# Perceiver block, key loop: whole-tile normalisation, one fp32 transpose of z, and both halves of G from split products on three tiles of four

## The chip, the cores and the metric

The kernel runs on one core of a Trainium2 chip. The metric is the device time of one execution in microseconds (us); lower is better. The core's engines, as the profile names them: PE (TensorE, matrix products; PEld is its weight loading), DVE (VectorE), ACT (ScalarE), POOL (GpSimd) and SP (SyncE, which only issues DMAs here). Each engine works through its own list of instructions in order, and the lists are tied together by semaphores that this kernel sets by hand.

## What is computed

A cross-attention block without a softmax, followed by a small self-attention and a feed-forward block on 64 tokens. Only the cross-attention's key side is touched by the change. Its reference, cut:

```python
Kn = _layernorm(K, ln1_g, ln1_b)          # K: 6272 context rows of 128
k = _split_heads(Kn @ wk, B, Nk)          # 16 heads of 64: 1024 columns
v = _split_heads(Vn @ wv, B, Nk)
kn = _l2norm(k)                           # each head of each row to length 1
attn = einsum('bhqd,bhkd->bhqk', qn, kn)
out = einsum('bhqk,bhkd->bhqd', attn, v)
```

Nothing nonlinear stands between the keys and the values, so the kernel first sums G = z^T kn over all rows (z is the layer-normalised context, 128 columns; kn the normalised keys, 1024 columns), and applies the values' weights and the queries to G afterwards.

## The kernel before

The 6272 context rows are 49 tiles of 128 rows. Tile 0 leads; then come 12 groups of 4 tiles, written as six bodies of two groups (the first and the last body are unrolled with extra work for queries and weights between, the four in the middle are a hardware loop). All engines run the same sequence of steps, one step for each tile s; the place of a step is its number in its group, 0 to 3, and at a step's place the engines also do the share of the *next* group's preparation that the code assigns to it.

For a tile s, in order of data:

- **z**: `stats`/`aggregate` (DVE) give mean and variance, `group_std` (ACT) the root for four tiles at once, `rstd` (DVE) its inverse, `z_shift` (POOL) two tiny operations, `make_z` (ACT, two tiles at place 0 and two at place 1) writes z of the next group. z is split into z_hi + z_lo, both in fp32r (a rounded format in which a product takes PE less time than in fp32): `z_high` on POOL or an ACT copy, `z_low` on POOL, in halves of a group.
- **zT**: at place 3, `transposes_split` (PE) transposes the four z_hi and the four z_lo tiles of the next group, in fp32r; `zT_out` (ACT) copies both results out of PSUM. It stands at ACT's place 2, so ACT waits there for PE.
- **keys** (PE): three fp32r products for each half of 512 columns into one of two PSUM buffers k_ps. keys(s) waits until the keys of tile s-2 have been normalised, half by half.
- **normalisation**, by halves of 512 columns: `square` (ACT, two instructions), `head_sums` (DVE, a reduction to 8 sums), `norm` (ACT, square root of 8 numbers), `inverse` (DVE), `normalise` (DVE, PSUM times inverse into kn). Each half's instruction starts as soon as that half is there. Between them stand DVE's stats and aggregates and ACT's make_z, as fillers.
- **G**: kn's upper half is split, `kn_high` (ACT copy, tile s-1 in step s) and `kn_low` (POOL subtraction). `add_g` (PE, two tiles behind keys) adds the lower half as one exact fp32 product (two matmul instructions, L947) and the upper half as three fp32r products (L952, L953, L955). Tiles 0 to 4 and the last tile add both halves exactly (L947, L958).

The order of ACT's step s, for instance, is (L585 to L604): group_std at place 0; square(s) twice; kn_high(s-1); norm half 0; one make_z; norm half 1; one make_z; at place 1 the copy of z_hi; at place 2 zT_out. After the 49 tiles a chain of small products finishes the block.

## Time and profile before

| | us |
|---|---|
| three runs, median (lowest to highest) | 203.18 (201.98 to 203.43) |
| span of the profiled execution | 200.7 |
| PE busy / PE weight load busy | 192.7 / 129.3 |
| DVE busy | 166.5 |
| ACT busy | 142.6 |
| POOL busy | 97.4 |

The profiled execution has its span as its own time; the runs' median stands 2.5 us above it. Busy time is the union of an engine's instructions. A matmul's end is modelled, so two consecutive matmuls overlap in the rows and their cost is read from start to start. On DVE and ACT, too, an instruction begins up to about 0.1 us before the one ahead of it has ended: what one costs in a full queue is the distance of the starts, and what a waiting engine sees is the end. Both are used below.

### The profile page before, as it was taken

Reading aid. Unit: us, or ns where it says so; the run is one execution under the profiler, and the core shown is the slowest. Engines: PE = TensorE matmul, PEld = TensorE weight load, DVE = VectorE, ACT = ScalarE, POOL = GpSimd, SP = SyncE. Lnnn points to the kernel's source line nnn. Section 1 sums busy time; section 2 is a strip of 40 time slices with the busy share of each in tenths; the row PEclk is TensorE's granted clock in tenths of the full one; section 3 lists DMA queues with packets and bytes.
Section 4 is the critical chain, followed back from the end, with each engine's and each line's share of the span. In section 5 each row is a group of like instructions: output and inputs, shape, how many; then the busy total and the mean of one; then the engine's idle time right before and its main releaser. Section 6 shows DMA issues by size and latency. Waiting matters only on the chain.

```text
span 200.7 us, 3302 instructions
## 1 busy us (share of the span) xinstructions
PE 192.7 (96%) x818; PEld 129.3 (64%) x818; DVE 166.5 (83%) x469; ACT 142.6 (71%) x363; POOL 97.4 (49%) x138
## 2 busy tenths in 40 slices
PE   7499999999999999999999999999999999999984
PEld 2265556767667676676766767667665677775533
DVE  2799999999898998989989899898888996422571
ACT  2587878888897888978889788897896765403000
POOL 3105708986484664846648466484764443010020
PEclk9999999999999999999999999999999999999999
DMA  5969200101001010010100101000000000000000
GB/s 178 375 202 292 60 5 3 49 0 54 0 12 47 0 52 0 9 44 0 52 0 11 42 0 52 0 0 0 0 0 0 0 3 0 0 0 0 3 2 7
DMA packets 5882, 7.78 MB, mean 39 GB/s; under 512 B 488, under 2 KB 3432, under 8 KB 5872
## 3 DMA queue, kind: packets, MB, share of 16 engines
q1 hardware_dynamic: 5216, 5.74, 9.9%
q10 hardware_dynamic: 512, 1.08, 1.5%
q0 software_dynamic: 144, 0.85, 1.1%
q8 instruction: 4, 0.07, 0.1%
q14 instruction: 6, 0.05, 0.1%
HBM read 7.64 MB, written 0.03 MB: 38 GB/s over the span
## 4 chain that ended last, share of the span: by engine, by line
PE 92%; DVE 3%; DMA 2%; issue 0%; SPq 0%; POOL 0%; POOLq 0%; ACT 0%
PE ps L947 21%; PE ps L936 12%; PE ps L937 11%; PE ps L938 11%; PE ps L953 5%; PE ps L955 5%; PE ps L952 5%; PE ps L964 4%; PE ps L919 4%; PE ps L958 3%; DMA ctx_s<-in_ctx 2%; PE ps L987 1%; PE ps L1069 1%; PE ps L1086 1%; PE ps L1076 1%; PE ps L998 1%
## 5 line engine op out<-in xcount | busy, mean ns | idle before, releaser
L378 POOL TENSOR_TENSOR kn_lo<-kn,kn_hi 128x512 fp32r<-128x512 f32 x43 | 55.5, 1290 | 45.7 <-ACT kn_hi L500 45.7
L678 DVE TENSOR_REDUCE n<-k_sq 128x8 f32<-128x512 f32 x98 | 63.1, 678 | 10.3 <-ACT k_sq L517 10.0
L694 DVE SCALAR_TENSOR_TENSOR kn<-rinv,ps 128x512 f32<-128x512 f32 x98 | 66.8, 681 | 0.9
L517 ACT ACTIVATE k_sq<-ps 128x512 f32<-128x512 f32 x98 | 56.9, 596 | 10.8 <-PE ps L938 7.5
L947 PE MATMUL ps<-kn,z 128*128 128x512 f32 x98 | 50.1, 593 | 0.0
L936 PE MATMUL ps<-wk_lo,zT_hi 128*128 128x512 f32 x98 | 42.3, 431 | 0.0
L937 PE MATMUL ps<-wk_hi,zT_lo 128*128 128x512 f32 x98 | 38.8, 396 | 0.0
L938 PE MATMUL ps<-wk_hi,zT_hi 128*128 128x512 f32 x98 | 38.7, 395 | 0.0
L952 PE MATMUL ps<-kn_hi,z_lo 128*128 128x512 f32 x43 | 34.2, 796 | 0.0
L500 ACT ACTIVATE kn_hi<-kn 128x512 fp32r<-128x512 f32 x43 | 26.8, 623 | 0.0
L522 ACT ACTIVATE nrm<-n 128x8 f32<-128x8 f32 x98 | 19.8, 202 | 8.7 <-DVE n L678 8.0
L509 ACT ACTIVATE z<-ctx_s,ln_c,ln_r 128x128 f32<-128x128 f32 x49 | 23.6, 483 | 0.7 <-DVE ln_c L665 0.6
L936 PEld LDWEIGHTS ps<-wk_lo,zT_hi 128*128 128x128 f32 x98 | 18.4, 188 | 6.3 <-issue 2.8
L937 PEld LDWEIGHTS ps<-wk_hi,zT_lo 128*128 128x128 f32 x98 | 18.5, 189 | 4.7 <-issue 1.2
L938 PEld LDWEIGHTS ps<-wk_hi,zT_hi 128*128 128x128 f32 x98 | 18.5, 188 | 4.4
L947 PEld LDWEIGHTS ps<-kn,z 128*128 128x128 f32 x98 | 18.3, 188 | 4.5
L686 DVE RECIPROCAL rinv<-nrm 128x8 f32<-128x8 f32 x98 | 19.1, 196 | 0.0
L372 POOL TENSOR_TENSOR z_lo<-z,z_hi 128x256 fp32r<-128x256 f32 x22 | 16.1, 731 | 3.7 <-ACT z_hi L599 1.9
L953 PE MATMUL ps<-kn_hi,z_hi 128*128 128x512 f32 x43 | 17.0, 396 | 0.0
L955 PE MATMUL ps<-kn_lo,z_hi 128*128 128x512 f32 x43 | 17.0, 396 | 0.0
L964 PE MATMUL ps<-zeros 128*128 128x512 bf16 x49 | 13.6, 416 | 1.3 <-DVE zeros L701 1.3
L953 PEld LDWEIGHTS ps<-kn_hi,z_hi 128*128 128x128 f32 x43 | 8.2, 190 | 10.3 <-issue 10.3
(162 smaller groups left out, 198.3 us busy)
## 6 DMA issues: line engine op xcount, KB each, us to landing
ctx_s<-in_ctx SPq DMA_DIRECT2D x12, 256.0 KB, 2.7
row<-in_rows POOLq DMA_DIRECT2D x1, 832.0 KB, 7.3
wk_s<-in_wk ACTq DMA_DIRECT2D x2, 256.0 KB, 3.5
wq_s<-in_wq ACTq DMA_DIRECT2D x1, 512.0 KB, 6.6
w_s<-in_w SPq DMA_DIRECT2D x2, 256.0 KB, 6.4
fc_q<-in_fc SPq DMA_DIRECT2D x2, 256.0 KB, 7.9
wv_s<-in_wv SPq DMA_DIRECT2D x1, 512.0 KB, 5.0
wo_s<-in_wo SPq DMA_DIRECT2D x1, 512.0 KB
```

What stands on the lines that cost most here:

```text
L378: nc.gpsimd.tensor_tensor(kn_lo[:, buf, :], kn[:, buf, HALF:INNER], kn_hi[:, buf, :].bitcast(F32), ALU.subtract).then_inc(kn_lo_ready, 1)
L500: nc.scalar.activation(kn_hi[:, buf, :], kn[:, buf, HALF:INNER], ACT.Copy).then_inc(kn_hi_ready, 1)
L517: nc.scalar.activation(k_sq[:, buf, half * HALF:(half + 1) * HALF], k_ps[buf][:, half, :], ACT.Square).then_inc(sq_ready, 1)
L678: nc.vector.tensor_reduce(n2[:, buf, half * HH:(half + 1) * HH], heads(k_sq[:, sq, :])[:, half * HH:(half + 1) * HH, :], AX_X, ALU.add).th ...
L694: nc.vector.scalar_tensor_tensor(heads(kn[:, buf, :])[:, h, :], rinv[:, buf, h].unsqueeze(2).broadcast_to([P, HH, XD]), 1.0 / TINY, k_ps[k ...
L936: mm(o, hi, wk_lo[:, c], start=True, stop=False)
L937: mm(o, lo, wk_hi[:, c], start=False, stop=False)
L938: mm(o, hi, wk_hi[:, c], start=False, stop=True).then_inc(k_ready, 1)
L947: last = mm(lower, z[:, slot, place, :], kn[:, buf, 0:HALF], start=first, stop=final)
L952: mm(upper, z_lo[:, slot, place, :], kn_hi[:, buf, :], start=False, stop=False)
L953: mm(upper, z_hi[:, slot, place, :], kn_hi[:, buf, :], start=False, stop=False)
L955: last = mm(upper, z_hi[:, slot, place, :], kn_lo[:, buf, :], start=False, stop=False)
```

## The change

Per part (s a tile, j its step in the body of eight; "place" is j mod 4):

- The eight fp32r transposes of a group become four fp32 transposes of z itself, into one PSUM bank. ACT copies the result once (zT_hi), and DVE subtracts (`zT_low`, 512 columns, at place 2, behind normalise). ident_r, zT_lo_ps and the second ACT copy go.
- z_hi and z_lo are now made on POOL alone, four tiles in one instruction each (`z_split`), at place 0 of the group's own first step; the ACT copy of z_hi at place 1 goes.
- `z_shift` on POOL goes; DVE does rstd and the two tiny operations (`z_scalars`) at place 3, one step earlier than before; group_std moves from place 0 to place 3.
- kn_hi and kn_lo have 1024 columns. On tiles whose place is not 0 (from tile 6 to tile 44, `split_from`) kn_high and kn_low work on all 1024 columns, and both halves of G are three fp32r products; tiles at place 0, and 45 to 47, keep the exact lower half.
- `add_g` becomes `add_high` (tile s-2) and `add_low` (tile s-3, one step later than before), with new counters; make_z waits for z_added (add_high done) rather than for g_added.
- head_sums, norm, inverse and normalise take a whole tile (16 heads, 1024 columns) in one instruction; squares stay two instructions. keys(s) waits for the whole of tile s-2's normalisation.
- Before the loop, head_sums(0) comes after the statistics of group 1, and zT_high/zT_low of group 0's last three tiles come behind norm(0) and normalise(0), now whole.

```diff
+        def split_from(j, last):
+            full = j % GROUP != 0 and not (last and (ITERS - 1) * BODY + 1 + j > LAST_FULL)
+            return 0 if full else HALF
...
 # POOL
+            def z_split(slot, group):
+                nc.gpsimd.tensor_scalar(z_hi[:, slot, :, :], z[:, slot, :, :], 1.0, 0.0, ALU.mult,
                                         ALU.add).then_inc(z_hi_ready, 1)
+                pool.wait_ge(z_hi_ready, group)
+                nc.gpsimd.tensor_tensor(z_lo[:, slot, :, :], z[:, slot, :, :], z_hi[:, slot, :, :].bitcast(F32),
                                         ALU.subtract).then_inc(z_lo_ready, 1)
...
+                    if place == 0 and not (first and j == 0):
+                        z_split(slot, i * 2 + j // GROUP)
+                    if place == 3 and not (last and j > GROUP):
+                        z_whole(i * 2 + (j // GROUP + 1))
                     if not first or j > GROUP:
-                        kn_low(s - 1, j % KN)
+                        kn_low(s - 1, j % KN, split_from((j - 1) % BODY, last and j > 0))
...
 # ACT, one step
-                    if place == 0 and prepare:
-                        group_std(slot, GROUP, group)
+                    if place == 3 and not last:
+                        group_std(1 - slot, GROUP, group + 1)
                     square(s, (1 + j) % 2)
                     if not first or j > GROUP:
-                        kn_high(s - 1, j % KN)
-                    norm(s, (1 + j) % KN, 0)
+                        kn_high(s - 1, j % KN, split_from((j - 1) % BODY, last and j > 0))
+                    norm(s, (1 + j) % KN)
                     if place in (0, 1) and prepare:
-                        make_z(slot, range(2 * place, 2 * place + 1), group)
-                    norm(s, (1 + j) % KN, 1)
-                    if place in (0, 1) and prepare:
-                        make_z(slot, range(2 * place + 1, 2 * place + 2), group)
-                    if place == 1 and prepare:
-                        act.wait_ge(z_ready, group * GROUP + (GROUP + 1))
-                        nc.scalar.activation(z_hi[:, slot, 2:GROUP, :], z[:, slot, 2:GROUP, :],
-                                             ACT.Copy).then_inc(z_hi2_ready, 1)
+                        make_z(slot, range(2 * place, 2 * place + 2), group)
                     if place == 2 and prepare:
-                        zT_out(slot, group + 3)
+                        zT_high(slot, group + 3)
...
 # DVE
+            def head_sums(s, sq, buf):
+                dve.wait_ge(sq_ready, s * 2 + 2)
+                nc.vector.tensor_reduce(n2[:, buf, :], heads(k_sq[:, sq, :]), AX_X, ALU.add).then_inc(n2_ready, 1)
...
+                    head_sums(s, (1 + j) % 2, (1 + j) % KN)
+                    if not last:
+                        if place == 0:
+                            dve.wait_ge(ctx_in[1 - slot], i * 16 + 32)
+                        if place < 2:
+                            stats(1 - slot, range(2 * place, 2 * place + 2))
+                        if place == 2:
+                            aggregate(1 - slot, range(GROUP))
+                        if place == 3:
+                            z_scalars(1 - slot, GROUP, group + 1)
+                    inverse(s, (1 + j) % KN)
+                    normalise(s, (1 + j) % 2, (1 + j) % KN)
+                    if place == 2 and prepare:
+                        zT_low(slot, group + 3)
...
 # PE
+            def add_high(s, buf, slot, place, at, group):
+                pe.wait_ge(kn_ready, s + 1)
+                if at:
+                    o, c = g_half(0)
+                    mm(o, z[:, slot, place, :], kn[:, buf, c], start=False, stop=False)
+                pe.wait_ge(kn_hi_ready, s - (FIRST_SPLIT - 1))
+                pe.wait_ge(z_lo_ready, group)
+                for half in range(at // HALF, 2):
+                    o, c = g_half(half)
+                    mm(o, z_lo[:, slot, place, :], kn_hi[:, buf, c], start=False, stop=False)
+                    last = mm(o, z_hi[:, slot, place, :], kn_hi[:, buf, c], start=False, stop=False)
+                last.then_inc(z_added, 1)
+
+            def add_low(s, buf, slot, place, at):
+                pe.wait_ge(kn_lo_ready, s - (FIRST_SPLIT - 1))
+                for half in range(at // HALF, 2):
+                    o, c = g_half(half)
+                    last = mm(o, z_hi[:, slot, place, :], kn_lo[:, buf, c], start=False, stop=False)
                 last.then_inc(g_added, 1)
...
-                        transposes_split(where(j + GROUP)[0], group * 2 + 2)
+                        transposes(where(j + GROUP)[0], group * GROUP + (2 * GROUP + 1))
```

## Rows read from the trace of the kernel before

**Rows 1.** Busy by stretch: length, PE, PEld, DVE, ACT, POOL busy, PE clock, DMA.

```profile
84.00:100.00 16.00, 16.00 (x72) 11.53 (x71) 15.28 (x43) 13.66 (x36) 9.77 (x12) 1.00 0.12 33
...
180.00:200.00 20.00, 16.59 (x86) 9.16 (x84) 8.55 (x28) 2.69 (x6) 1.99 (x4) 1.00 0.01 3
```

**Rows 2.** Chain that ended last, in order of time: start, us, what.

```profile
86.05 0.64 PE ps L919 x8
...
98.58 0.64 PE ps L919 x8
```

**Rows 3.** Timeline, PE, one tile at place 0: start, us, instruction.

```profile
89.55 0.40 PE L936 MATMUL ps<-wk_lo,zT_hi 128*128 128x512 f32 x1
...
90.95 1.02 PE L947 MATMUL ps<-kn,z 128*128 128x512 f32 x2
...
92.04 0.40 PE L953 MATMUL ps<-kn_hi,z_hi 128*128 128x512 f32 x1
92.27 0.40 PE L955 MATMUL ps<-kn_lo,z_hi 128*128 128x512 f32 x1
```

**Rows 4.** Groups by line and form: shapes, count, busy us, mean ns, idle before.

```profile
L694 DVE SCALAR_TENSOR_TENSOR kn<-rinv,ps 128x512 f32<-128x512 f32 x98 | 66.8, 681 | 0.9
L678 DVE TENSOR_REDUCE n<-k_sq 128x8 f32<-128x512 f32 x98 | 63.1, 678 | 10.3 <-ACT k_sq L517 10.0
L378 POOL TENSOR_TENSOR kn_lo<-kn,kn_hi 128x512 fp32r<-128x512 f32 x43 | 55.5, 1290 | 45.7 <-ACT kn_hi L500 45.7
L500 ACT ACTIVATE kn_hi<-kn 128x512 fp32r<-128x512 f32 x43 | 26.8, 623 | 0.0
L372 POOL TENSOR_TENSOR z_lo<-z,z_hi 128x256 fp32r<-128x256 f32 x22 | 16.1, 731 | 3.7 <-ACT z_hi L599 1.9
L599 ACT ACTIVATE z_hi<-z 128x256 fp32r<-128x256 f32 x11 | 4.6, 418 | 0.4
L722 DVE TENSOR_TENSOR wk_lo<-ps,wk_hi 128x512 fp32r<-128x512 f32 x2 | 1.3, 666 | 0.0
L387 POOL TENSOR_SCALAR w_g<-w_s,cst_col 128x512 f32<-128x512 f32 x1 | 0.7, 697 | 0.0
L671 DVE TENSOR_TENSOR zT_lo<-ps,zT_hi 128x128 fp32r<-128x128 f32 x2 | 0.6, 279 | 0.2 <-ACT zT_hi L488 0.2
```

**Rows 5.** Timeline, DVE and ACT in the steady loop, places 3 to 1.

```profile
88.33 1.28 DVE L678 TENSOR_REDUCE n<-k_sq 128x8 f32<-128x512 f32 x2 [0.69 <-ACT k_sq L517]
...
89.64 0.21 ACT L522 ACTIVATE nrm<-n 128x8 f32<-128x8 f32 x1 [0.16 <-DVE n L678]
...
90.36 0.20 DVE L686 RECIPROCAL rinv<-nrm 128x8 f32<-128x8 f32 x1
90.59 0.69 DVE L694 SCALAR_TENSOR_TENSOR kn<-rinv,ps 128x512 f32<-128x512 f32 x1
...
91.28 1.26 DVE L678 TENSOR_REDUCE n<-k_sq 128x8 f32<-128x512 f32 x2
...
92.34 0.48 ACT L509 ACTIVATE z<-ctx_s,ln_c,ln_r 128x128 f32<-128x128 f32 x1
92.59 0.29 DVE L645 BATCH_NORM_STATS2 bn<-ctx_s 128x6 f32<-128x128 f32 x1
92.72 0.19 ACT L522 ACTIVATE nrm<-n 128x8 f32<-128x8 f32 x1
92.82 0.48 ACT L509 ACTIVATE z<-ctx_s,ln_c,ln_r 128x128 f32<-128x128 f32 x1
...
96.62 1.11 ACT L517 ACTIVATE k_sq<-ps 128x512 f32<-128x512 f32 x2
```

**Rows 6.** Timeline, ahead of the loop: z_scalars on DVE, first keys of the second tile.

```profile
8.47 0.16 DVE L662 TENSOR_TENSOR ln_mr<-mv,ln_r 128x4 f32<-128x4 f32 x1
8.67 0.17 DVE L665 TENSOR_SCALAR ln_c<-ln_mr 128x4 f32<-128x4 f32 x1
...
14.47 0.58 PE L936 MATMUL ps<-wk_lo,zT_hi 128*128 128x512 f32 x1
```

More of the change, by code:

```diff
@@ L782, in body @@
                     prepare = not (last and j >= GROUP)
-                    if place == 0 and prepare:
-                        rstd(slot, GROUP, group)
-                    head_sums(s, (1 + j) % 2, (1 + j) % KN, 0)
                     if place == 2 and not last:
                         dve.wait_ge(bn_ready, group * GROUP + (2 * GROUP + 1))
-                    head_sums(s, (1 + j) % 2, (1 + j) % KN, 1)
-                    for half in range(2):
-                        inverse(s, (1 + j) % KN, half)
-                        if place < 2 and not last:
-                            if place == 0 and half == 0:
-                                dve.wait_ge(ctx_in[1 - slot], i * 16 + 32)
-                            stats(1 - slot, range(2 * place + half, 2 * place + half + 1))
-                        if place == 2 and not last:
-                            aggregate(1 - slot, range(half, half + 1))
-                        if place == 3 and half == 0 and not last:
-                            aggregate(1 - slot, range(2, GROUP))
-                        normalise(s, (1 + j) % 2, (1 + j) % KN, half)
+                    head_sums(s, (1 + j) % 2, (1 + j) % KN)
[12 more added lines that the diff above has]
+                        zT_low(slot, group + 3)
                     if first:
@@ L912, in transposes @@
                 last.then_inc(zT_ready, 1)
-            def transposes_split(slot, halves):
-                pe.wait_ge(z_lo_ready, halves)
-                for part, to in ((z_hi, zT_hi_ps), (z_lo, zT_lo_ps)):
-                    for j in range(GROUP):
-                        last = nc.tensor.transpose(to[:, j * P:(j + 1) * P], part[:, slot, j, :], ident_r[:, :])
-                last.then_inc(zT_ready, 1)
             def keys(s, buf, slot, place, set_no=None, lead=False):
@@ new lines, in add_exact @@
+            def add_exact(s, buf, slot, place, first=False, final=False):
+                pe.wait_ge(kn_ready, s + 1)
+                for half in range(2):
+                    o, c = g_half(half)
+                    last = mm(o, z[:, slot, place, :], kn[:, buf, c], start=first, stop=final)
+                    if half == 0 and final:
+                        last.then_inc(g_added, 1)
+                last.then_inc(g_added, 1)
+            def add_high(s, buf, slot, place, at, group):
+                pe.wait_ge(kn_ready, s + 1)
+                if at:
[8 more added lines that the diff above has]
+                last.then_inc(z_added, 1)
@@ L1044, in body @@
                         if j == 1:
-                            add_g(0, 0, 2, 0, first=True, split=False)
-                    else:
-                        add_g(s - 2, (j - 1) % KN, *where((j - 2) % BODY), split=not first or j - 1 >= FIRST_SPLIT)
+                            add_exact(0, 0, 2, 0, first=True)
+                    elif first and j - 1 < FIRST_SPLIT:
+                        add_exact(s - 2, (j - 1) % KN, *where(j - 2))
+                    else:
+                        t = (j - 2) % BODY
+                        add_high(s - 2, (j - 1) % KN, *where(t), split_from(t, last and j >= 2), i * 2 + (j - 2) // GROUP)
+                    if not first or j - 2 >= FIRST_SPLIT:
+                        t = (j - 3) % BODY
+                        add_low(s - 3, (j - 2) % KN, *where(t), split_from(t, last and j >= 3))
                     if first:
@@ L1057, in _ @@
             body(ITERS - 1, last=True)
-            add_g(TILES - 2, (TILES - 2) % KN, *where(BODY - 2))
-            add_g(TILES - 1, (TILES - 1) % KN, *where(BODY - 1), final=True, split=False)
+            n = TILES - 3
+            add_low(n, n % KN, *where(BODY - 3), split_from(BODY - 3, True))
+            n = TILES - 2
+            add_high(n, n % KN, *where(BODY - 2), split_from(BODY - 2, True), ITERS * 2 - 1)
+            add_low(n, n % KN, *where(BODY - 2), split_from(BODY - 2, True))
+            add_exact(TILES - 1, (TILES - 1) % KN, *where(BODY - 1), final=True)
             for half in range(2):
```

148 lines of the change are left out of this document (47 added, 101 removed).

## The prediction

> **What bounds the kernel now.** I first read busy time by stretch [rows 1]. In the loop PE is busy all of 16.00 us, at full clock, DVE 15.28, ACT 13.66 and POOL 9.77. A full PE could still be a PE whose rows merely overlap, so the next view is the chain that ended last [rows 2]. There the transposes of one group stand 12.53 us behind those of the group before (86.05 and 98.58), with nothing but PE between. The third view takes that group apart by starts [rows 3]. Six products of keys run from 89.55 to 90.95, which is 0.233 us each. From 90.95 to 92.04 go one exact fp32 product and one fp32r product, so the exact one costs 1.09 - 0.23 = 0.86. A tile is 9 x 0.233 + 0.86 = 2.96, four are 11.8, and the eight transposes on the chain add 0.64 [rows 2]: 12.5. PE sets the end. The reader should see two more things. DVE is only 5% behind it: its one regular idle piece is 0.69 us before the head sums at place 3, waiting for squares [rows 5]. And ACT and DVE hand each tile back and forth: head sums, root, inverse, then z and squares of the next tile. Today this works by halves, so that one engine has the second half while the other has the first.
>
> **PE, what the change gives.** A half of G as three fp32r products is 3 x 0.233 = 0.70 against 0.86: 0.16 us saved per tile. split_from is full for 3 tiles of the first body, 6 in each of the four middle ones and 3 in the last, 30 tiles, so 4.8 us in all and 0.48 a group. Four fp32 transposes replace eight of fp32r that took 0.64 [rows 2]. No fp32 transposes of this loop are in the trace: at the cheapest they cost as much each, 0.32, and at the dearest twice as much, 0.64, which saves nothing. I take 0.44, as each output tile has the same size and the input is wider. PE's group falls by 0.48 + 0.20 to 11.85 us. If PE stayed the bound, 30 x 0.16 + 11 x 0.20 = 7.0 us would go.
>
> The Trainium skill ("TensorE: Matmul & The Clock Gate", in "Wait — 56ns, not 53.3ns?") gives 215.7 ns from start to start for 512 columns on a warm array, where this trace shows 233; by the page a split half would save 0.21 us and 30 tiles 6.4 us, an estimate from its figure, and by the rows it is the 4.8 above.
>
> **DVE's work.** The price of a 1024-column instruction is not in the trace. A bound from above is two of 512 end to end, 1.36 us; one from below is the two without one's start-up: between 128 and 512 columns a PSUM subtraction grows from 0.279 to 0.666, 1.01 ns a column, so 0.678 + 0.516 = 1.19 [rows 4]. I take 1.19 for head_sums and normalise alike, and 1.11 in a full queue, where starts are some 0.08 closer than ends (two head sums together take 1.28, not 1.36 [rows 5]). So per tile the two whole instructions cost 2.22 where four halves took 4 x 0.60 = 2.40. What is given back: inverse and normalise now stand directly behind each other at every place, and the pair's distance is then 0.23 (90.36 to 90.59 [rows 5]); z_scalars has two tiny operations more, each waiting for the one before, 0.20 apart (8.47 to 8.67 [rows 6]); zT_low takes 0.67, or 0.59 in the queue [rows 4].
>
> **The hand-over, which decides.** Measure each step from the start of its head_sums to the start of the next.
>
> - Places 0 and 1. ACT may start norm(s) only when the whole tile's sums are there: 1.19 + 0.03 (89.61 to 89.64 [rows 5]). Then two make_z follow, 0.10 after norm and 0.38 each (92.72 to 92.82, 92.34 to 92.72), and only behind them the squares of the next tile, 1.11 for both [rows 5]. head_sums now waits for both, +0.03. Sum: 1.19 + 0.03 + 0.10 + 0.76 + 1.11 + 0.03 = 3.22. DVE's own list there is 1.11, two stats (0.29 each at most), 0.23, 1.11: 3.03 at most. So DVE waits 0.2 or more for ACT. Before, the squares' first half let DVE go on, and a step at place 0 took what PE allowed, 2.96.
> - Place 2. ACT has one PSUM copy behind norm and is early. DVE: sums 1.19, hand-over to ACT and back 0.03 + 0.20 + 0.03, of which the four aggregates hide most; then 0.23, 1.11 and zT_low 0.59: 3.38.
> - Place 3. rstd and the two tiny operations start at 1.11 and end with inverse at 1.59, which covers the root's round trip; + 0.23 + 1.11 = 2.93.
>
> A group: 2 x 3.22 + 3.38 + 2.93 = 12.75 against 12.53, +0.22. PE's 11.85 fits in, with gaps ahead of keys(s), which now waits for the whole of normalise(s-2). The middle bodies are 8 groups: +1.8.
>
> **ACT's and POOL's costs, hidden.** kn_high of 1024 columns: from 256 to 512 a copy grows by 0.205 [rows 4], so 0.623 + 0.41 = 1.03. It runs while DVE does the 1.19 of head sums; were it dearer than about 1.2, or begun late, norm would be late by the rest at three places of four. The second zT copy, the copy of z_hi and a root per tile go, together about 1.2 us a group, and pay for the 3 x 0.41. POOL: kn_low grows by 2.18 ns a column from 256 to 512 (0.731 to 1.290), so 1024 take 2.41; three of these, one of 1.29, z_split's 0.70 and 1.29 make 10.5 of 12.75. z_split stands at place 0 ahead of kn_low of the last tile and behind a whole kn_low; what is late by it is that kn_low, which PE wants two steps on, behind keys and add_high of another tile, some 1 us later than it comes. add_low's step later is cover for just this. SP's DMAs of the context wait for z_ready as before, a group ahead of their use, and no queue entry is moved past them; POOL issues none in the loop.
>
> **Ends.** Ahead of the loop keys(2) started at 14.47 [rows 6]; now zT_low for it stands behind the aggregates of group 1, whole head sums, z_scalars and a whole normalise: about 1.1 later for PE, 0.5 for the chain of head sums, which I count. In the first body (two groups, tiles to 4 exact on both sides, so nothing saved, and query work on ACT and DVE on top of the hand-over) I put 0.5 a group, 1.0. In the last body extra products make PE the bound again: it saves 0.5 there (split halves and one set of transposes). It also takes back 1.0: its keys were 1.73 ahead of the same tile's head sums (89.55, 91.28 [rows 3, 5]), and as an engine that waits only for normalise(s-2) it is about 2.7 ahead. The last tile's whole-tile pass costs 0.4 more than halves before the final exact product. Sum: 0.5 + 1.0 + 1.8 - 0.5 - 1.0 + 0.4 = +2.2. The profiled execution becomes 200.7 + 2.2 = 202.9 us, and with the 2.5 that the median stands above the span, 205.4; I say 205.5.
>
> **Rivals.**
>
> 1. *PE stays the bound* (ends on the other side). For it speaks the full row of PE, and that DVE's count of instructions falls. It needs the four distances to sum to 11.85, 0.9 less than the rows give; it decides from there. Then 7.0 go, about 1 comes back ahead of the loop: 197. Chance 0.08.
> 2. *DVE alone is the bound.* If ACT's part of the hand-over is hidden in a way I do not see, places 0 and 1 take DVE's own 2.9 and a group 12.1, 0.65 less than in my case: 205.5 - 8 x 0.65 = 200.3. Against it: ACT takes its list in order, and the squares stand behind make_z. Chance 0.10. The Trainium skill ("VectorE: DVE Perf Modes", "Rules for kernel authors") advises for chained Vector operations to minimise their count and not the semaphores; by this rule merging the halves is a gain, as in this rival, and in my case the gain on DVE is there and is lost in the wait.
> 3. *POOL becomes the bound.* POOL's 10.5 us leave 2.2 a group. If its wide subtractions need over 3.15 us instead of 2.41 (beside a busier DVE and ACT), it sets the group; at a quarter slower overall, 13.1, that is +3 on mine: 208.5 to 210. In rows its operation of 512 costs 1.29 beside a DVE that is 95% busy, which speaks against. Chance 0.12. PE's clock falling in its new gaps would cost more, but it stayed at 1.00 in the tail with PE busy for 16.59 of 20 us [rows 1]; I count this in the same chance.
>
> **Numbers.** My case has 0.70. Its own range is 203.3 to 208.3: the bound of 1.36 for wide instructions adds 0.17 at places 0 and 1 and twice that at 2 and 3, 1.0 a group, were it fully true; I allow a third of it; and downward 0.03 less at each hand-over gives 0.25 a group, 2 us. The overall range takes in rival 2, 200 to 208.5, and leaves out rival 1 and most of rival 3, 0.20. 1% of the median, 2.0 us, is about what a measurement of this kernel can tell from no change. Slower by more than that: two thirds of my case and all of rival 3 nearly, 0.55; within it: 0.27, from the rest of my case; faster: rivals 1 and 2, 0.18.
>
> **What would show it.** Distance of group to group near 12.75 in the chain, which passes through ACT and DVE instead of PE alone. Gaps of PE ahead of keys (L936), with waits for DVE's kn. DVE idle for 0.2 to 0.3 before head_sums at places 0 and 1, released by the squares. head_sums and normalise of 1.19 to 1.22, kn_high 1.03, kn_low 2.41, norm at once behind the sums. I am wrong if wide instructions are much cheaper than 1.1, or if PE still has no gaps in the loop.

## The result, and the profile after

The changed kernel takes 230.1 us (median of four runs, 227.85 to 233.27) against 203.31 of the kernel before on the same chip: a ratio of 1.126, with a 95% interval of 1.116 to 1.136. The sign was forecast, the size was not: 205.5 was predicted, 208.5 was the top of the range. Executions of one kernel fall into faster and slower ones, the slower at a lower granted clock: medians and ranges here are of all of them, ratios of the faster ones alone, and the profiled execution after is a slower one (time 233.27, span 231.5, granted clock between 0.66 and 0.90 in parts of its first 75 us). The loop behind them ran at a granted clock of 1.00.

The page of the kernel after: busy time, and the chain that ended last by engine.

```profile
PE 197.3 (85%) x802; PEld 133.9 (58%) x804; DVE 190.8 (82%) x354; ACT 138.4 (60%) x292; POOL 123.9 (54%) x105
...
DVE 40%; PE 28%; issue 14%; ACT 12%; DMA 2%; ACTq 1%; DVEq 1%; POOL 0%; POOLq 0%; SPq 0%
```

Busy time by stretch, after, the two stretches of [rows 1].

```profile
84.00:100.00 16.00, 13.38 (x56) 9.56 (x54) 15.27 (x25) 11.67 (x25) 11.16 (x7) 1.00 0.06 16
180.00:200.00 20.00, 18.75 (x90) 13.60 (x89) 16.34 (x21) 12.63 (x26) 12.90 (x10) 1.00 0.00 1
```

PE now stands still for 2.6 of 16 us, and the chain runs through DVE and ACT. DVE is busy for 15.27 us, as before (15.28 in [rows 1]), but with 25 instructions in place of 43, in a loop that makes fewer tiles in that time. So DVE's instructions must have become longer than their work. The groups by line and form show which ones; they answer to [rows 4].

```profile
L666 DVE SCALAR_TENSOR_TENSOR kn<-rinv,ps 128x1024 f32<-128x1024 f32 x49 | 59.8, 1221 | 2.4
L654 DVE TENSOR_REDUCE n<-k_sq 128x16 f32<-128x1024 f32 x49 | 59.5, 1215 | 11.5 <-ACT k_sq L502 11.2
L638 DVE TENSOR_TENSOR ln_mr<-mv,ln_r 128x4 f32<-128x4 f32 x12 | 17.3, 1446 | 0.4
...
L641 DVE TENSOR_SCALAR ln_c<-ln_mr 128x4 f32<-128x4 f32 x12 | 7.0, 582 | 0.4
...
L371 POOL TENSOR_TENSOR kn_lo<-kn,kn_hi 128x1024 fp32r<-128x1024 f32 x30 | 71.9, 2396 | 41.9 <-ACT kn_hi L482 41.9
...
L482 ACT ACTIVATE kn_hi<-kn 128x1024 fp32r<-128x1024 f32 x30 | 31.7, 1058 | 23.8 <-DVE kn L666 23.5
```

Two operations on 128 x 4 numbers, each of which took 0.16 to 0.17 us in [rows 6], now average 1.45 and 0.58 us. The timeline of place 3 after (DVE and POOL) shows what they run beside.

```profile
92.10 1.21 DVE L654 TENSOR_REDUCE n<-k_sq 128x16 f32<-128x1024 f32 x1
92.75 2.40 POOL L371 TENSOR_TENSOR kn_lo<-kn,kn_hi 128x1024 fp32r<-128x1024 f32 x1 [0.79 <-ACT kn_hi L482]
93.23 0.17 DVE L632 RECIPROCAL ln_r<-ln_std 128x4 f32<-128x4 f32 x1
...
93.43 1.74 DVE L638 TENSOR_TENSOR ln_mr<-mv,ln_r 128x4 f32<-128x4 f32 x1
...
95.12 0.62 POOL L362 TENSOR_SCALAR z_hi<-z 128x512 fp32r<-128x512 f32 x1
95.21 0.56 DVE L641 TENSOR_SCALAR ln_c<-ln_mr 128x4 f32<-128x4 f32 x1
95.67 0.24 DVE L659 RECIPROCAL rinv<-nrm 128x16 f32<-128x16 f32 x1
...
97.08 1.21 DVE L654 TENSOR_REDUCE n<-k_sq 128x16 f32<-128x1024 f32 x1
```

kn_low runs on POOL from 92.75 to 92.75 + 2.40 = 95.15, and ln_mr ends at 93.43 + 1.74 = 95.17. The next POOL operation, z_hi, ends at 95.12 + 0.62 = 95.74, and ln_c at 95.21 + 0.56 = 95.77. Each tiny DVE operation ends with the POOL operation that was under way when it started. The reciprocal ln_r, of the same 128 x 4 size and beside the same kn_low, takes 0.17. POOL loses nothing: kn_low is 2.396 on average. inverse and normalise stand behind the two operations, and PE's keys behind normalise: the step of place 3 is 97.08 - 92.10 = 4.98 us, where 2.93 was forecast.

Where POOL is idle, the same two instructions of the same kernel cost what [rows 6] said, ahead of the loop (9.06) and at place 3 of the first body (31.53) alike (timeline, DVE):

```profile
9.06 0.16 DVE L638 TENSOR_TENSOR ln_mr<-mv,ln_r 128x4 f32<-128x4 f32 x1
9.26 0.17 DVE L641 TENSOR_SCALAR ln_c<-ln_mr 128x4 f32<-128x4 f32 x1
...
31.53 0.16 DVE L638 TENSOR_TENSOR ln_mr<-mv,ln_r 128x4 f32<-128x4 f32 x1
31.73 0.17 DVE L641 TENSOR_SCALAR ln_c<-ln_mr 128x4 f32<-128x4 f32 x1
```

All 24 of them take 17.3 + 7.0 = 24.3 us; at 0.16 and 0.17 they would take 4.0.

Where the 28.6 us lie by which this execution (231.5) missed the 202.9 of my sum is read from the starts of head sums of tiles 1, 9 and 41, the first tiles of the first, second and last body. Timeline of DVE before:

```profile
14.79 1.25 DVE L678 TENSOR_REDUCE n<-k_sq 128x8 f32<-128x512 f32 x2
...
41.11 1.27 DVE L678 TENSOR_REDUCE n<-k_sq 128x8 f32<-128x512 f32 x2
...
141.44 0.66 DVE L678 TENSOR_REDUCE n<-k_sq 128x8 f32<-128x512 f32 x1
```

And after:

```profile
18.34 1.21 DVE L654 TENSOR_REDUCE n<-k_sq 128x16 f32<-128x1024 f32 x1
...
50.44 1.21 DVE L654 TENSOR_REDUCE n<-k_sq 128x16 f32<-128x1024 f32 x1
...
172.60 1.21 DVE L654 TENSOR_REDUCE n<-k_sq 128x16 f32<-128x1024 f32 x1
```

The middle bodies take 122.2 us, 15.3 a group, against 100.3 before and the 8 x 12.75 = 102.0 of my sum: 20.2 us of the miss. Tile 1 is at 18.3 instead of 15.3 (3.0), the first body takes 32.1 instead of 27.3 (4.8), and the last body with the tail is 0.7 longer than I had it. Of the 20.2, place 3 makes 16.4 (8 x 2.05), and the other three places, at 3.33 on average (3.29 and 3.38 in turn), 3.27 and 3.53, make 2.5 (8 x 0.31); the other 1.3 lie in the first two groups, where the granted clock was 0.89.

### The profile page after: what moved, and what is told of

Same layout as the page of the kernel before. It is cut to its first block, busy times and chain, and to the rows that moved or that the text cites. A ratio compares the mean times of both kernels' runs of the same rounds, so it can differ in the third digit from the quotient of the medians.

```text
span 231.5 us, 3072 instructions
## 1 busy us (share of the span) xinstructions
PE 197.3 (85%) x802; PEld 133.9 (58%) x804; DVE 190.8 (82%) x354; ACT 138.4 (60%) x292; POOL 123.9 (54%) x105
## 4 chain that ended last, share of the span: by engine, by line
DVE 40%; PE 28%; issue 14%; ACT 12%; DMA 2%; ACTq 1%; DVEq 1%; POOL 0%; POOLq 0%; SPq 0%
DVE n L654 16%; ACT k_sq L502 8%; DVE kn L666 6%; DVE ln_mr L638 6%; PE ps L894 4%; ACT z L494 4%; PE ps L896 3%; PE ps L895 3%; DVE zT_lo L647 3%; DVE rinv L659 3%; PE ps L936 2%; PE ps L906 2%; DMA ctx_s<-in_ctx 2%; PE ps L930 2%; PE ps L921 2%
## 5 line engine op out<-in xcount | busy, mean ns | idle before, releaser
L371 POOL TENSOR_TENSOR kn_lo<-kn,kn_hi 128x1024 fp32r<-128x1024 f32 (+1 forms) x43 | 88.6, 2060 | 58.8 <-ACT kn_hi L482 58.8
L654 DVE TENSOR_REDUCE n<-k_sq 128x16 f32<-128x1024 f32 x49 | 59.5, 1215 | 11.5 <-ACT k_sq L502 11.2
L666 DVE SCALAR_TENSOR_TENSOR kn<-rinv,ps 128x1024 f32<-128x1024 f32 x49 | 59.8, 1221 | 2.4
L482 ACT ACTIVATE kn_hi<-kn 128x1024 fp32r<-128x1024 f32 (+1 forms) x43 | 39.9, 927 | 24.3 <-DVE kn L666 24.0
L922 PE MATMUL ps<-kn_hi,z_hi 128*128 128x512 f32 x73 | 29.4, 403 | 0.0
L507 ACT ACTIVATE nrm<-n 128x16 f32<-128x16 f32 x49 | 10.6, 216 | 31.0 <-DVE n L654 30.4
L638 DVE TENSOR_TENSOR ln_mr<-mv,ln_r 128x4 f32<-128x4 f32 (+1 forms) x13 | 17.5, 1347 | 0.4
L921 PEld LDWEIGHTS ps<-kn_hi,z_lo 128*128 128x128 f32 x73 | 14.2, 195 | 6.0 <-issue 3.1
L930 PEld LDWEIGHTS ps<-kn_lo,z_hi 128*128 128x128 f32 x73 | 14.0, 192 | 3.6
L936 PE MATMUL ps<-zeros 128*128 128x512 bf16 x47 | 13.1, 417 | 1.6 <-DVE zeros L672 1.3
L365 POOL TENSOR_TENSOR z_lo<-z,z_hi 128x512 fp32r<-128x512 f32 x11 | 13.9, 1267 | 0.9
```

Source lines behind the costliest of these rows:

```text
L371: nc.gpsimd.tensor_tensor(kn_lo[:, buf, at:INNER], kn[:, buf, at:INNER], kn_hi[:, buf, at:INNER].bitcast(F32), ALU.subtract).then_inc(kn_l ...
L482: nc.scalar.activation(kn_hi[:, buf, at:INNER], kn[:, buf, at:INNER], ACT.Copy).then_inc(kn_hi_ready, 1)
L638: nc.vector.tensor_tensor(ln_mr[:, slot, 0:count], mv[:, slot, 0:count, 0], ln_r[:, slot, 0:count], ALU.mult).then_inc(mr_ready, 1)
L654: nc.vector.tensor_reduce(n2[:, buf, :], heads(k_sq[:, sq, :]), AX_X, ALU.add).then_inc(n2_ready, 1)
L666: nc.vector.scalar_tensor_tensor(heads(kn[:, buf, :]), rinv[:, buf, :].unsqueeze(2).broadcast_to([P, XH, XD]), 1.0 / TINY, k_ps[kbuf].rear ...
L921: mm(o, z_lo[:, slot, place, :], kn_hi[:, buf, c], start=False, stop=False)
```

## Experiments

Where a label is quoted, its text was on record before the run. Distances of steps are read from head sums to head sums, as in the prediction.

**1 to 3: whose wait is it?** First the two operations go back to POOL, in front of z_split at place 0; DVE keeps rstd at place 3. z_shift is that of the kernel before, and all else is as changed.

```diff
+            def z_shift(slot, group):
...
                     if place == 0 and not (first and j == 0):
+                        if not (last and j >= GROUP):
+                            z_shift(where(j + GROUP)[0], i * 2 + (j // GROUP + 1))
                         z_split(slot, i * 2 + j // GROUP)
...
                         if place == 3:
-                            z_scalars(1 - slot, GROUP, group + 1)
+                            rstd(1 - slot, GROUP, group + 1)
```

> The changed kernel, with the two tiny operations of z_scalars in the loop (ln_mr, ln_c) back on POOL, at place 0 ahead of z_split; DVE keeps rstd. Theory (T): on DVE, ln_mr lasts 1.74 us in the loop instead of 0.16 because it runs beside POOL's wide kn_low and does not finish before POOL's instruction does; ln_c (0.56) does the same beside z_split. Both gone, the step at place 3 falls from 4.98 to about 2.9 us, a group from 15.07 to about 12.95, and eleven groups give back some 23 us of the 229: 204 to 208 us, still not faster than before, as the hand-over through ACT at places 0 and 1 (3.29 and 3.27) stays. Rival (R): the loss is in the wide instructions and the waits for whole tiles, and the long ln_mr only fills a wait that would be there anyway: then the time stays above 220.

Measured: 208.91 us (208.45 to 210.63), a ratio to the kernel before of 1.027 (1.015 to 1.039). The steps are 3.29, 3.27, 3.53 and 2.91, a group 13.0 to 13.1. So 21 of the 27 us that the change costs go with these two operations. Place 3 is then within 0.02 of my 2.93, but that is partly luck: the 2.93 held 0.4 for the two operations, which are gone here.

Second, they stay on DVE at place 3, but as operations on one column each, with the other factor as a per-partition scalar: eight instructions in place of two.

```diff
-                            z_scalars(1 - slot, GROUP, group + 1)
+                            rstd(1 - slot, GROUP, group + 1)
+                            dve.wait_ge(r_ready, group + 3)
+                            for n in range(GROUP):
+                                last_op = nc.vector.tensor_scalar(ln_mr[:, 1 - slot, n:n + 1], mv[:, 1 - slot, n, 0:1],
+                                                                  ln_r[:, 1 - slot, n:n + 1], -1.0, ALU.mult, ALU.mult)
...
+                            for n in range(GROUP):
+                                last_op = nc.vector.tensor_scalar(ln_c[:, 1 - slot, n:n + 1], ln_mr[:, 1 - slot, n:n + 1],
+                                                                  1.0, None, ALU.add)
```

> The changed kernel; ln_mr and ln_c stay on DVE at the same place and beside the same POOL instructions, but each is made by four operations on one element per partition that read one tensor plus a scalar pointer or constant. T, in the form that only a DVE instruction with a second streamed SBUF operand waits for POOL: each of the eight takes under 0.2 us, z_scalars in all about 0.9, the step at place 3 about 3.3 us, a group about 13.4: 207 to 212 us. Rival (R2): any tiny DVE operation that waits for the one before it is slow at this place: then they last 1 us and more in sum and the time stays near 229.

Measured: 215.3 us (214.64 to 216.05), ratio 1.060 (1.047 to 1.074); steps 3.29, 3.27, 3.53, 3.61. The eight instructions beside the same kn_low (timeline):

```profile
96.01 2.41 POOL L371 TENSOR_TENSOR kn_lo<-kn,kn_hi 128x1024 fp32r<-128x1024 f32 x1 [0.79 <-ACT kn_hi L482]
...
96.69 0.58 DVE L767 TENSOR_SCALAR ln_mr<-mv,ln_r 128x1 f32<-128x1 f32 x4
97.31 0.34 DVE L772 TENSOR_SCALAR ln_c<-ln_mr 128x1 f32<-128x1 f32 x4
```

Both sets are done by 97.65, while kn_low runs on to 98.42. The same arithmetic, at the same place, beside the same POOL work, isn't held. It costs its own 0.58 + 0.34 us and what stands behind it, which is why this kernel is 6 us slower than the first. The top of my range, 212, was some 3 us too low: I had 3.3 for place 3, and it takes 3.61.

The edit changes three things at once: the operation, the number of SBUF tensors that it reads, and its columns. The four columns alone are not what holds an operation, as the reciprocal ln_r has them too and takes 0.17 beside the same kn_low.

Third, z_scalars unchanged, and kn_low on POOL cut into two instructions of 512 columns. If the tiny operation waits for the POOL instruction under way, it should be done with the first half, and the second tiny one with the second half.

```diff
-                nc.gpsimd.tensor_tensor(kn_lo[:, buf, at:INNER], kn[:, buf, at:INNER], kn_hi[:, buf, at:INNER].bitcast(F32),
-                                        ALU.subtract).then_inc(kn_lo_ready, 1)
+                for c in range(at, INNER, HALF):
+                    low = nc.gpsimd.tensor_tensor(kn_lo[:, buf, c:c + HALF], kn[:, buf, c:c + HALF],
+                                                  kn_hi[:, buf, c:c + HALF].bitcast(F32), ALU.subtract)
+                low.then_inc(kn_lo_ready, 1)
```

> The changed kernel with POOL's kn_low of 1024 columns issued as two instructions of 512. T, in the form that DVE waits for the end of the POOL instruction in flight: ln_mr ends with the first or second of them, so it falls to 0.3 to 1.0 us, and ln_c then waits for the next, 0.5 to 1.3 us; their sum stays near 2.3 us or falls a little, the time stays at 225 to 231. If instead DVE waits until POOL is idle, ln_mr stays at 1.7 us; if the length of POOL's instruction has nothing to do with it, both stay at 1.74 and 0.56.

Measured: 223.34 us in one run, a little below the 225 to 231 that I had put on it. Timeline, POOL and DVE:

```profile
100.02 2.56 POOL L372 TENSOR_TENSOR kn_lo<-kn,kn_hi 128x512 fp32r<-128x512 f32 x2 [0.65 <-ACT kn_hi L484]
...
100.70 0.64 DVE L640 TENSOR_TENSOR ln_mr<-mv,ln_r 128x4 f32<-128x4 f32 x1
101.37 1.23 DVE L643 TENSOR_SCALAR ln_c<-ln_mr 128x4 f32<-128x4 f32 x1
```

ln_mr ends at 101.34, 1.32 after the pair on POOL began, which is one half; ln_c ends at 102.60, and the second half at 102.58. The wait follows the POOL instructions one by one. The two last 1.87 together, and the step of place 3 takes 4.56 instead of 4.98: DVE is free with the second half, and no longer waits for z_hi behind it.

**4 to 6: the same in the kernel before.** z_scalars on DVE at place 0 of the kernel before, in front of the head sums, where POOL has nothing to do:

```diff
-                    if place == 0 and prepare:
-                        z_shift(slot, group)
...
                     if place == 0 and prepare:
-                        rstd(slot, GROUP, group)
+                        z_scalars(slot, GROUP, group)
```

> The kernel before with z_shift moved from POOL to DVE, behind rstd at place 0, where in its trace POOL is idle (90.76 to 92.42) and nothing else changed. T: without a POOL instruction beside them the two operations take 0.16 to 0.24 us each, and the time stays within 1 us of the kernel before. Rival (R2): they last over 1 us in a loop also here, and the time rises by 5 us or more.

Measured: 205.08 us, one run, inside what runs of the kernel before show (201.7 to 205.2). Timeline, POOL and DVE:

```profile
104.64 1.29 POOL L378 TENSOR_TENSOR kn_lo<-kn,kn_hi 128x512 fp32r<-128x512 f32 x1 [2.09 <-ACT kn_hi L498]
...
106.58 0.16 DVE L660 TENSOR_TENSOR ln_mr<-mv,ln_r 128x4 f32<-128x4 f32 x1
106.77 0.17 DVE L663 TENSOR_SCALAR ln_c<-ln_mr 128x4 f32<-128x4 f32 x1
...
107.60 1.29 POOL L378 TENSOR_TENSOR kn_lo<-kn,kn_hi 128x512 fp32r<-128x512 f32 x1 [1.66 <-ACT kn_hi L498]
```

They stand between two kn_low and take 0.16 and 0.17. What was wrong with the move was not the engine but the moment.

Then the kernel before with one more DVE instruction in each group, at place 3 beside kn_low; nothing reads its result. Once it multiplies two tensors of 128 x 4, once one column by a per-partition scalar.

```diff
                         if place == 3 and half == 0 and not last:
+                            nc.vector.tensor_tensor(probe[:, :], col[:, 0:GROUP], col[:, GROUP:2 * GROUP], ALU.mult)
```

```diff
                         if place == 3 and half == 0 and not last:
+                            nc.vector.tensor_scalar(probe[:, 0:1], col[:, 0:1], col[:, 1:2], 1.0, ALU.mult, ALU.mult)
```

> The kernel before plus one DVE instruction a group: a product of two 4-column SBUF tensors into a scratch tile at place 3, behind inverse of half 0, where POOL has just begun its kn_low of 1.29 us. T: it ends with POOL's instruction, so it lasts 0.9 to 1.2 us instead of 0.16; of that DVE can absorb 0.69 a group, so the time rises by 2 to 5 us. Rival: 0.16 us each and no change of time.

> The same with one DVE instruction that reads one element per partition and a scalar pointer (one streamed SBUF operand), at the same place. T: 0.2 us each beside the same POOL instruction, the time within 1 us of the kernel before. If it too lasts 1 us, every DVE instruction at this place waits, whatever it reads.

Measured, one run each: 203.94 and 202.49 us. Timeline of the first:

```profile
90.06 1.29 POOL L379 TENSOR_TENSOR kn_lo<-kn,kn_hi 128x512 fp32r<-128x512 f32 x1 [1.75 <-ACT kn_hi L501]
...
90.31 1.05 DVE L802 TENSOR_TENSOR probe<-cst_col 128x4 f32<-128x4 f32 x1
```

Timeline of the second:

```profile
89.52 1.29 POOL L379 TENSOR_TENSOR kn_lo<-kn,kn_hi 128x512 fp32r<-128x512 f32 x1 [2.40 <-ACT kn_hi L501]
...
89.70 0.16 DVE L802 TENSOR_SCALAR probe<-cst_col 128x1 f32<-128x1 f32 x1
```

The instruction with two tensors ends at 91.36, with kn_low (91.35), though it depends on nothing that POOL or any other engine makes; where no POOL work ran beside it, it took 0.11. The other takes 0.16. The 2 to 5 us that I had put on the time did not come: 203.94 lies inside what runs of the kernel before show beside it (202.06 to 206.04). The step with the probe takes 3.92 instead of 2.95, but the one ahead of it fell from 3.64 to 3.0, so a group grew by only some 0.25 (12.53 to 12.78), as DVE had part of the 1 us to spare there.

**7 to 9: what is left, 208.9 against 203.** All three start from the first experiment. In one, a part of make_z goes ahead of norm on ACT, so that the squares come sooner behind it:

```diff
-                    norm(s, (1 + j) % KN)
                     if place in (0, 1) and prepare:
-                        make_z(slot, range(2 * place, 2 * place + 2), group)
+                        make_z(slot, range(2 * place, 2 * place + 1 + place), group)
+                    norm(s, (1 + j) % KN)
+                    if place == 0 and prepare:
+                        make_z(slot, range(1, 2), group)
```

> a_shift_pool (208.9 us) with one change in ACT's order: make_z moves ahead of norm into the time in which ACT waits for the head sums, one of two at place 0 and both at place 1. Theory (H, the hand-over through ACT): a step at place 0 is 1.22 + norm + two make_z + squares, and each make_z taken out of it gives 0.38. Place 0 falls from 3.29 to about 2.93, place 1 from 3.27 to DVE's own 2.92; a group from 13.01 to about 12.3; ten groups give 6 to 7 us: 201.5 to 204, about equal to the kernel before or 1% faster. Rival (D, DVE's list alone sets the pace after the mend): nothing moves, 208 to 210.

Measured: 207.34 us (206.25 to 209.83), ratio 1.020 (1.011 to 1.029), steps 3.13 to 3.22, 3.08 to 3.18, 3.52, 2.91. This missed the 201.5 to 204 expected: I had not seen that kn_high then starts 0.3 us late behind DVE's normalise and pushes norm back, so only 0.1 to 0.2 a step is gained.

In the other two the head sums go back to halves, once with norm, inverse and normalise (a_halves), once alone, with the rest by whole tiles (a_mixed). The core of the second:

```diff
-                dve.wait_ge(sq_ready, s * 2 + 2)
-                nc.vector.tensor_reduce(n2[:, buf, :], heads(k_sq[:, sq, :]), AX_X, ALU.add).then_inc(n2_ready, 1)
+                for half in range(2):
+                    dve.wait_ge(sq_ready, s * 2 + (1 + half))
+                    nc.vector.tensor_reduce(n2[:, buf, half * HH:(half + 1) * HH],
+                                            heads(k_sq[:, sq, :])[:, half * HH:(half + 1) * HH, :], AX_X,
+                                            ALU.add).then_inc(n2_ready, 1)
```

> a_shift_pool with the normalisation by halves again, as in the kernel before: head_sums, norm, inverse and normalise in two instructions each, keys waiting half by half; all else as in a_shift_pool. H: the first half's squares let DVE go on, so places 0 and 1 come down to DVE's own list; DVE's work by halves is 11.84 + 0.60 for zT_low = 12.4 a group against 13.01: 202.5 to 205.5. Rival: if merging the halves was a gain (fewer instructions), halves are slower than 208.9.

> a_shift_pool (208.9 us, group 13.01) with head_sums alone by halves, each behind its own half of the squares; norm, inverse and normalise stay whole. H, in the form that what costs is head_sums waiting for both squares: at places 0 and 1 the way from head_sums to head_sums is 1.28 + 0.03 + 0.14 + 0.76 + 0.59 + 0.03 = 2.83, below DVE's own list of about 2.97, so places 0 and 1 fall from 3.28 to 2.97, places 2 and 3 rise by 0.06; a group 12.5: 203 to 205.5, as with everything by halves. If norm or normalise being whole is what costs, the steps at places 0 and 1 stay near 3.28.

Measured: 203.95 us (202.28 to 206.52, ten runs), ratio 1.003 (0.999 to 1.008), and 205.05 (203.23 to 206.85), ratio 1.001 (0.994 to 1.008). A group takes 12.5 us in the first and 12.6 in the second. The wait of head sums for both squares is nearly all of the rest of the loss; splitting norm, inverse and normalise as well adds nothing that can be told. Busy by stretch of the one with all in halves:

```profile
100.00:148.00 48.00, 46.22 (x194) 34.68 (x193) 47.29 (x128) 43.78 (x101) 41.63 (x32) 1.00 0.04 11
```

DVE is busy for 47.29 of 48.00 us, PE for 46.22. The 0.7 us a group that PE saves do not shorten the loop, since zT_low has filled DVE.

**10 to 12: only the split of G.** z stays as before: split first, transposed in fp32r, so DVE gets no zT_low; z_shift on POOL; all by halves. Both halves of G are split on 3 tiles of 4, with the low product one step later as in the change, and kn_high as two copies around norm of the first half:

```diff
-                    if not first or j > GROUP:
-                        kn_high(s - 1, j % KN)
+                    if split:
+                        kn_high(s - 1, j % KN, 0 if full else 1)
                     norm(s, (1 + j) % KN, 0)
...
+                    if split and full:
+                        kn_high(s - 1, j % KN, 1)
                     norm(s, (1 + j) % KN, 1)
```

> The kernel before with one part of the change alone: both halves of G from split products on three tiles of four (add_high, add_low a step later, kn_hi and kn_lo of 1024 columns). Transposes, z's split, z_shift on POOL and the normalisation by halves stay as before; ACT's wide kn_high is issued as two copies of 512, one ahead of norm half 0 and one ahead of norm half 1. By PE's price of 0.16 us a tile PE's group falls from 12.53 to 12.05, DVE's list (11.84) and POOL's (11.0) fit: 30 x 0.16 = 4.8 us less at most, 198 to 202 us, faster by 1 to 2%. Rival: ACT (11.1 of work a group) or DVE with its waits for roots is the next bound just behind PE, and the time stays within 1% of the kernel before.

Measured: 233.38 us (230.13 to 235.46), ratio 1.140 (1.132 to 1.148). The expected 198 to 202 was missed. The steps of a group are 3.2, 2.95, 3.7 and 5.4 to 5.5. The page of waits from 84 to 132 us (engine and line, what it waited for, us in total, times, longest):

```profile
ACT z L518 <- PE ps L983: 7.3, 3, 2.5
PEld ps L932 <- POOL z_lo L378: 6.8, 3, 2.3
```

And its timeline (ACT) with one of the three waits for L983:

```profile
116.39 0.49 ACT L518 ACTIVATE z<-ctx_s,ln_c,ln_r 128x128 f32<-128x128 f32 x1 [2.39 <-PE ps L983]
```

make_z at place 1 writes the fourth z of a group over the one of two groups earlier and waits for g_added, which its low product (L983) signals. That product had moved one step later, so ACT stands for 2.4 us with the squares of the next tile queued behind it; the split and the transposes of z come late after it. The changed kernel has z_added and a later split for just this; I had left these out. The next run lets the release of z be as before: both halves split at places 1 and 2 only, and the low product of places 0 and 3 in the step of the high one.

```diff
-            full = j % GROUP != 0 and not (last and (ITERS - 1) * BODY + 1 + j > LAST_FULL)
+            full = j % GROUP in (1, 2) and not (last and (ITERS - 1) * BODY + 1 + j > LAST_FULL)
...
+                        if split_from(t, last and j >= 3) == 0:
+                            add_low(s - 3, (j - 2) % KN, *where(t), 0)
...
+                        if split_from(t, last and j >= 2):
+                            add_low(s - 2, (j - 1) % KN, *where(t), HALF)
```

> The kernel before, as in the run that splits both halves of 3 tiles of 4, but with both halves split on the tiles at places 1 and 2 only, and with the low product of the tiles at places 0 and 3 added in the same step as their high products, as the kernel before does it; the low product of places 1 and 2 stays one step later. In the run with 3 tiles of 4 a group took 15.2 us, and its page of waits shows ScalarE waiting 2.5 us of every group to make the last tile of z, for TensorE's low product of the same place two groups earlier, which that order had put one step later; the split of z on POOL and its transposes came behind it (SyncE and the DMAs are not in this chain). Theory A (that wait alone made the run slow): the step of 5.4 us falls to 3.0 to 3.7, the group takes 12.1 to 12.6 us (two tiles of four are shorter by about 0.2 us each on TensorE, 12.53 before), and the time is 198 to 205 us. Rival B (the two pieces of the wide high copy and the 2.4 us low part on POOL cost it beside the split of z, whatever the release): the group stays above 13.5 us and the time above 214 us. Rival C (both, half each): 13 us a group, 206 to 212 us.

Measured: 200.23 us (200.02 to 200.76), ratio 0.984 (0.975 to 0.992). This is faster than both kernels: its highest run lies below the lowest of the kernel before beside it (202.1). The gain is small, 1.6%, and by the interval 0.8 to 2.5%. Busy by stretch:

```profile
100.00:148.00 48.00, 48.00 (x207) 35.80 (x205) 45.30 (x124) 44.22 (x117) 39.43 (x38) 1.00 0.04 11
```

PE is full again, and the steps sum to 12.21 us a group: 12.53 less twice 0.16. The edit did two things, though: z is released in time, and kn_low is wide on two tiles of four instead of three. The run by itself does not say which of them brought the 33 us.

The last run takes the tile at place 3 in as well, with all its products in one step, so that z is still released in time.

```diff
-            full = j % GROUP in (1, 2) and not (last and (ITERS - 1) * BODY + 1 + j > LAST_FULL)
+            full = j % GROUP != 0 and not (last and (ITERS - 1) * BODY + 1 + j > LAST_FULL)
...
-                        if split_from(t, last and j >= 2):
-                            add_low(s - 2, (j - 1) % KN, *where(t), HALF)
+                        at = split_from(t, last and j >= 2)
+                        if at or t % GROUP == 3:
+                            add_low(s - 2, (j - 1) % KN, *where(t), at)
```

> The kernel before, as in the run that splits both halves on the tiles at places 1 and 2, and on those at place 3 as well, whose low products (both halves) stand in the same step as the high ones, so that z is released as in the kernel before. This is the split of the kernel changed (3 tiles of 4) with the release of z unchanged. Theory A (the late release was all that made the first such run slow, and POOL has the time): a third exact product of 0.86 us becomes 0.70, the group falls from 12.21 to 12.05 us, and over 10 such tiles the time falls by 1.6 us, to 198.6 us (197.5 to 200). Rival B (the low part of the tile at place 3, 2.4 us on POOL, is not there when TensorE comes to it one step earlier than in that first run): TensorE waits for it in every group; the low part ends about 7.0 us after the tile's head sums and is wanted about 6.9 us after, so 0 to 0.5 us a group, and the time is 199 to 203 us.

Measured: 218.67 us (218.0 to 222.84), ratio 1.078 (1.067 to 1.088), steps 3.77, 3.75, 3.74, 2.95. Theory A, that the late release was all that made the first such run slow, is refuted: with the release in time and three wide tiles, 18 of the 33 us are still there. Rival B had the right place and far too small a price. Timeline of place 0, POOL, ACT and PE:

```profile
102.93 2.40 POOL L384 TENSOR_TENSOR kn_lo<-kn,kn_hi 128x1024 fp32r<-128x1024 f32 x1 [1.26 <-ACT kn_hi L507]
...
105.57 0.20 POOL L364 TENSOR_TENSOR ln_c<-one_zero,ln_mr 128x4 f32<-128x4 f32 x1
...
105.89 0.49 ACT L518 ACTIVATE z<-ctx_s,ln_c,ln_r 128x128 f32<-128x128 f32 x1 [0.86 <-POOL ln_c L364]
106.29 0.61 ACT L507 ACTIVATE kn_hi<-kn 128x512 fp32r<-128x512 f32 x1
...
106.98 2.39 POOL L384 TENSOR_TENSOR kn_lo<-kn,kn_hi 128x1024 fp32r<-128x1024 f32 x1 [1.21 <-ACT kn_hi L507]
...
109.42 0.73 PE L983 MATMUL ps<-kn_lo,z_hi 128*128 128x512 f32 x2 [0.80 <-POOL kn_lo L384]
```

A kn_low of 2.4 us delays ln_c; make_z waits 0.86 for it on ACT; the second piece of kn_high is queued behind make_z, and the next kn_low behind that; PE then waits 0.80 for it. The group is not late by that one wait alone but by 2 us, as each late step delays the next kn_low again. How the rest divides I didn't take apart. With the low product one step later and z released by a counter of its own, as the change has it, place 3 might be had too, but no run shows it: that version on the old transposes was not built, since by my reading z_hi would need a buffer more.

## Why the prediction was wrong, point by point

- **The step that failed** is the term "z_scalars has two tiny operations more, each waiting for the one before, 0.20 apart", and with it place 3 = 2.93. It priced two DVE instructions by rows from ahead of the loop [rows 6], where POOL has nothing to do. At place 3 they stand beside kn_low and z_split, and the two measured 1.74 + 0.56 = 2.3 us where 0.4 was put. Place 3 became 4.98. This is 16.4 of the 20.2 us missed in the middle bodies; the two operations back on POOL take 21 us off the median. With them there place 3 is 2.91.
- None of the rivals held it. Rival 3 looked for trouble between POOL and DVE, but on the wrong side: kn_low was to get slower, and it kept 2.396.
- **The Trainium skill** ("SBUF — State Buffer", "Who interferes with whom") says that a Vector instruction with two SBUF inputs contends with a GpSimd instruction that reads SBUF, that `tensor_scalar` can do so in its two-port modes, that reductions never do, and that whichever starts first has the shared port for its whole length while the other fully blocks. By this rule ln_mr costs the rest of the POOL instruction, up to 2.4 us, at this very place, and ln_c the same. The traces agree: 1.74 beside 2.40, 0.64 and 1.23 beside halves of 1.28, 1.05 for the probe with two tensors, 0.16 for the one without, 1.21 for the reduction beside kn_low; POOL, which came first, loses nothing. A POOL instruction held by a DVE one that came first is in none of the rows shown. The forecast didn't weigh it. With it place 3 would have been put about 2 us higher, and the eight groups of the middle bodies alone 16 us.
- **The hand-over** was right in kind and nearly in size. Places 0 and 1 were forecast at 3.22 and take 3.33 and 3.27; place 2, 3.38 and 3.53; wide instructions at 1.19 measure 1.22, kn_high 1.03 measures 1.058, kn_low 2.41 measures 2.396. A group without the held operations is 13.0 to 13.1 (12.75 predicted), and its cause is shown by a_mixed: head sums by halves bring it to 12.6. By my sum the change without the failed term was to be at 205.5; the run that takes it out is at 208.9, just above the 208.5 that was the top of the range. So these terms too were small, by 0.3 a group or 2.5 us over the middle bodies. The lower end of that case's range, 203.3, is written 0.1 to 0.2 lower than its own terms give (205.5 - 8 x 0.25); nothing hangs on it.
- **PE.** 0.16 us for a split half was right (12.53 to 12.21 with two of them a group). Four fp32 transposes take 103.79 - 103.43 = 0.36 us in the queue, 0.44 was taken. PE's 11.85 us a group never became the bound, as forecast.
- **Rival 2** took merging as a gain on DVE, by the rule to minimise the count of operations. Here the kernel with fewer instructions is the slower one: 208.9 with whole tiles, 205.05 and 203.95 with halves. DVE's own time did fall, from 12.35 us a group (a_halves) to 12.14 (the first experiment), and the wait for the later square cost more.
- **The ends.** Tile 1 came 3.0 later than forecast. The run with the one-column operations, whose code ahead of the loop is the same, has tile 1 at 14.89 and its granted clock at 1.00 from 10 to 15 us, against 0.71 in the profiled execution after. There head sums of tile 0 start at 13.71 instead of 11.39, and then the same hold strikes once more: ln_c starts at 15.32, 0.07 behind a POOL subtraction of 1.26, and takes 1.22 instead of 0.17. So 1.1 of the 3.4 us between these two executions is the failed step again; what part of the other 2.3 is the clock isn't settled. In the first body the step of tile 8 takes 5.97 us: ln_mr is held there for 2.31 us, as it starts 0.10 behind a kn_low of 2.38, and ln_c for 0.97 beside another POOL operation. That is 3.0 of the 4.8; the rest is in the early steps, and I didn't divide it.

## What to carry to other kernels

Before you move even a 0.2 us operation to DVE, see whether it reads two SBUF tensors, or is a `tensor_scalar` of several fp32 columns from SBUF to SBUF, and what POOL runs at that moment: it costs what is left of POOL's instruction, and the longer POOL's instructions are made, the more. Price an operation by a row from the place where it will stand, not by one from a quiet part of the kernel. When a product is moved one step later, list who waits for its signal: buffers are released by it too, and ACT stood for 2.4 us because of that. Before you merge two halves, ask who works on the first half meanwhile: here ACT and DVE did, and merging the head sums cost 0.4 us a group.

## What the runs showed of the hardware

- A DVE operation on 128 x 4 numbers took 0.16 us beside an idle POOL and up to 2.31 us beside a POOL subtraction of 2.38, ending with it to within some 0.03 us. An operation on 128 x 4 with one tensor (`tensor_scalar`) was held likewise, for up to 1.23 us in place of 0.17. Not held beside POOL's subtractions were the reduction, the reciprocal, the statistics, operations with one operand in PSUM, and one-column `tensor_scalar`.
- The held time counts as DVE's busy time on the page, and the page names no releaser for it: only the mean duration of the group, against the same operation elsewhere, gives it away.
